# Pair 1's softmax exponential placed after pair 2's copies, and eight identity products instead of twelve ahead of the row list

## The diff under test

The call of `softmax_exp(1)` on ScalarE moves from before the three copies of pair 2's turned queries and keys to behind them. The other pairs' calls stay where they were. On TensorE the run of identity products between the placing products and the list has eight products in place of twelve.

```diff
             for n in range(-4, PAIRS):
                 if n == 0:
                     root_inverse(a, AT_2B, 2, EARLY, T)
-                if n == 1:
-                    softmax_exp(1)
                 if 0 <= n + 1 < PAIRS:
                     turned_queries(n + 1, 0)
                     if n == 0:
                         softmax_exp(0)
                     turned_keys(n + 1)
                     turned_queries(n + 1, 1)
+                if n == 1:
+                    softmax_exp(1)
                 if n + 4 == PAIRS - 1:
                     a.wait_ge(b["shift"], 2)
                 if 0 < n + 4 < PAIRS:
@@
             t.matmul(bank[6][:, 0:E - 1], TOT[:, :], parts["starts"], start=True, stop=True).then_inc(c["placed"], 1)
-            keep_busy(12, 0)
+            keep_busy(8, 0)
             for q in range(N2):
                 if q in (0, 4, 8, 16, 24):
                     t.wait_ge(c["steps"], (0, 4, 8, 16, 24).index(q) + 1)
```

## The program it belongs to

```python
def _L0_attn_ref(x, W_dkv, W_uk, W_uv, W_dq, W_uq, W_qr, W_kr, W_out, ...):
    c_kv = x @ W_dkv
    ...
    key_c = (c_kv @ W_uk)[bi, idx].reshape(B_, L_, kk, N_HEAD, D_HEAD)
    value = (c_kv @ W_uv)[bi, idx].reshape(B_, L_, kk, N_HEAD, D_HEAD)
    query_c = ((x @ W_dq) @ W_uq).reshape(B_, L_, N_HEAD, D_HEAD)
    query_r = _pope(...)            # softplus, then a rotation by position
    key_r = _pope(...)
    scores = (einsum(q_c, k_c) + einsum(q_r, key_r)) * scale
    attn = jax.nn.softmax(scores, axis=-1)
    out = einsum(attn, v)
    return out.transpose(0, 2, 1, 3).reshape(B_, L_, N_HEAD * D_HEAD) @ W_out

def _L0_ffn_ref(x, w_router, w_gate, w_up, w_down):
    probs = softmax(xf @ w_router.T)
    topw, topi = jax.lax.top_k(probs, 2)
    topw = topw / sum(topw)
    # every row: sum over its two experts of topw * down(silu(gate) * up)

x = x + _L0_xattn_ref(ctx_1024, ctx_1024, _layernorm(x), ...)
x = x + _L0_attn_ref(_layernorm(x), ...)
x = x + _L0_ffn_ref(_layernorm(x), ...)
```

## Baseline

| what | before |
|---|---|
| time, median of 3 runs | 445.99 us (444.79 to 447.88) |
| profiled execution: time, span | 444.27 us, 442.4 us |
| TensorE busy | 395.7 us (89%) |
| VectorE, ScalarE, GpSimd busy | 317.5, 312.5, 231.3 us |
| granted clock of TensorE, whole span | 0.966 of full |
| granted clock, 261.4 to 264.8, 264.8 to 269.1, 269.1 to 271.7 us | 1.00, 0.60, 1.00 |
| granted clock, 324.6 to 329.9, 329.9 to 331.3, 331.3 to 335.3 us | 0.50, 0.91, 1.00 |
| latent attention, one turn of the pipeline from 271.7 us on | 6.60 us |

### One profiled run, no edit

The page is one execution under the profiler, slowest core; times in us unless marked ns, Lnnn a source line. Parts: engine busy times, 40 slices in busy tenths (PEclk is TensorE's granted clock), DMA queues, the critical chain, the costliest instruction groups (busy, mean ns, idle before and its releaser), DMA issues. The chain is left out here.

```text
span 442.4 us, 13987 instructions
## 1 busy us (share of the span) xinstructions
PE 395.7 (89%) x4106; PEld 317.0 (72%) x4106; DVE 317.5 (72%) x939; ACT 312.5 (71%) x892; POOL 231.3 (52%) x445
## 2 busy tenths in 40 slices
PE   2889999999999999999997859998887999999930
PEld 2467777777777777777765646677687999999930
DVE  5567887888888888878875675888975565555636
ACT  4478888898888898888886676743214777777524
POOL 0735656556556556566542156782004777775530
PEclk9999999999999999999999998999958999999995
DMA  6234333321333111111000000000200221111026
GB/s 179 75 85 136 102 89 90 100 85 45 96 89 92 45 36 46 37 36 47 25 3 1 0 1 0 3 1 1 96 1 25 56 55 50 54 50 45 30 74 242
DMA packets 21201, 25.67 MB, mean 58 GB/s; under 512 B 4464, under 2 KB 17712, under 8 KB 21040
## 3 DMA queue, kind: packets, MB, share of 16 engines
q1 hardware_dynamic: 18688, 21.04, 16.3%
q0 software_dynamic: 2048, 4.20, 3.2%
q10 hardware_dynamic: 432, 0.02, 0.1%
HBM read 21.05 MB, written 4.19 MB: 57 GB/s over the span
## 5 line engine op out<-in xcount | busy, mean ns | idle before, releaser
L430 ACT ACTIVATE PR<-PS,nmax 128x257 f32<-128x257 f32 x256 | 118.0, 474 | 25.6 <-DVE nmax L620 25.5
L620 DVE TENSOR_REDUCE nmax<-PS 128x1 f32<-128x257 f32 x256 | 91.0, 417 | 36.3 <-PE PS L951 36.3
L958 PE MATMUL PS<-I,PR 128*128 128x128 f32 x512 | 66.4, 273 | 0.0
L1168 PE MATMUL PS<-XGT,GU 128*128 (+1 forms) x468 | 59.8, 279 | 0.0
L958 PEld LDWEIGHTS PS<-I,PR 128*128 128x128 f32 x512 | 58.0, 141 | 0.3 <-issue 0.3
L1168 PEld LDWEIGHTS PS<-XGT,GU 128*128 128x128 f32 x468 | 56.6, 196 | 0.0
L306 POOL TENSOR_TENSOR O<-OM 128x64 f32<-128x64 f32 x64 | 20.4, 319 | 67.1 <-DVE OM L640 67.1
L378 POOL DMA_INDIRECT XG<-x_table,IDX x32 | 30.7, 959 | 44.6 <-DVE IDX L850 35.2
L430 ACT ACTIVATION_READ_ACCUMULATOR PR<-PS,nmax 128x1 f32 x256 | 52.0, 203 | 0.0
L951 PE MATMUL PS<-KV,QM 32*128 32x257 f32 x512 | 45.8, 427 | 1.9 <-ACT PR L430 1.2
L301 POOL TENSOR_TENSOR CR<-CR,CL 128x256 f32<-128x256 f32 x64 | 39.2, 614 | 10.1 <-DMA CR<-ctxT 10.1
(11 more groups left out here) (192 smaller groups left out, 755.4 us busy)
## 6 DMA issues: line engine op xcount, KB each, us to landing
CR<-ctxT SPq DMA_DIRECT2D x64, 128.0 KB, 2.1
WE<-w_experts SPq DMA_DIRECT2D x8, 576.0 KB, 3.8
Y<-y_table SPq DMA_DIRECT2D x4, 512.0 KB, 4.9
NAMES<-lanes SPq DMA_DIRECT2D x1, 1288.0 KB, 6.1
X<-x SPq DMA_DIRECT2D x4, 256.0 KB, 4.3
x_table<-xe SPq DMA_DIRECT2D x4, 256.0 KB, 2.8
out<-X SPq DMA_DIRECT2D x4, 256.0 KB, 2.3
XG<-x_table,IDX POOLq DMA_INDIRECT x32, 2.6
```

The lines of the kernel that those rows point to most:

```text
L430: a.activation(PR[:, j % 2, gr, 0:S], src, ACT.Exp, bias=bias, accum_out=rsum[:, j % 2, gr:gr + 1]).then_inc(exped, 1)
L620: v.tensor_reduce(nmax[:, gr:gr + 1], bank[gr][:, 0:S], AX.X, ALU.max, negate=True).then_inc(max_ready, 1)
L958: ins = t.transpose(bank[4 + ch][:, 128 * gr:128 * gr + 128], PR[:, j % 2, gr, KC * ch:KC * ch + KC], I128[:, :])
L1168: ins = t.matmul(bank[bk][:, 128 * n:128 * n + 128], GU[:, s % WRING, half + 128 * n:half + 128 * n + 128], XGT[:, bass.ds(tile_of(s, own) ...
```

## Expected

TensorE was taken as the chain's engine, bound by its waits and the clock at which it resumes; 0.95 + 1.6 + 0.6, about 3.1 us off 445.99, gave 442.9 us, range 441.0 to 445.6.

## Measured

New time over old: 0.9875, so faster.

With both edits the kernel takes 440.3 us (median of 4 executions, 439.06 to 440.51), against 445.39 us for the kernel before (4 executions, 443.58 to 447.88): a ratio of 0.9875, 95% interval 0.9844 to 0.9906.

What follows compares the result with a forecast made beforehand.

Steps and rivals of the forecast that it cites:

- the larger part: Pair 1's softmax moved behind pair 2's copies: projection of pair 4 gains 0.95 us by starting earlier, about 1.6 by clock.
- the worth of the eight products: In front of the list: the masks let it start earlier, but only 0.6 us comes through to the gathers.
- the softmax behind the copies: Copies fill ScalarE's idle 1.82 us; pair 4's projection starts some 0.95 us earlier and takes 2.22 us, not 3.91.
- 0.6 us from a shorter run of products ahead of the list: List can start at 330.1 instead of 331.14; VectorE idles only 0.66 us before reading it, so 0.6 us comes through.
- The prediction's 1.5 us for the shorter run itself: Ahead of the list, twelve products are 24 passes in 4.54 us, 0.19 each; eight end 1.5 us earlier, at 329.8.
- the fear that a clock left at half would cost 2 us in the list: If the shorter run leaves the clock at half, the list's 32 passes take 0.19 instead of 0.13 us each: 2 us.

## Afterwards

### Why the prediction was wrong

It forecast 442.9 us, 3.1 us less, and gave a chance of 0.14 to a gain of over 1%; measured were 440.3 us, 5.1 us or 1.25% less. The direction and the mechanism of the larger part were right. The step that failed is the worth of the eight products, and the range ended 0.7 us too high.

- **The main cause of the gain is that TensorE stands still less in two waits, for ScalarE's copies and for the gathered rows, and leaves them at full clock.** Between the two traces 4.30 us are gained, 2.79 of them by the granted clock alone: the projection of pair 4 takes 2.29 us in place of 3.91 (1.62 us), and the stretch from VectorE's reading of the list to the first expert's down product 8.87 in place of 10.04 (1.17 us, the first twelve passes at full clock instead of half; the gathered rows came as late as before). The other 1.51 us are an earlier start of the projection (0.91) and of the list's reading (0.60).
- **Right: the softmax behind the copies, 0.95 us of earlier start and 1.6 us of clock.** Traced: 0.91 and 1.62 (the forecast's 3.91 less 2.22 is 1.69, rounded down). TensorE's second group of turned queries waited for the first of the copies, not for the second as the prediction says; both come earlier. That the slow projection was the clock and not its inputs was shown by seven idle products put into TensorE's pause in the kernel before, the softmax left in its place: the projection started as late as before and took 2.22 us, and the kernel 441.07 us against 444.63.
- **Right: 0.6 us from a shorter run of products ahead of the list.** Traced: 0.60. The list itself started 1.04 us earlier against the placing products and then waited 0.16 us for VectorE's masks; VectorE's idle time of 0.66 us before it reads the list is gone, as foreseen. The prediction's 1.5 us for the shorter run itself were too much: its 16 passes took 3.37 us (3.58 with the eight products alone) in place of 4.54 for 24, whose last passes had been at full clock already. Nor do the 0.6 us always need the shorter run: in the kernel with those seven idle products in TensorE's pause all twelve stood ahead of the list, the clock rose sooner in them, and the stretch from pair 2's scores to the reading of the list was 63.59 us as well.
- **Wrong: that these 0.6 us are all that the eight products bring.** This is the step that failed; the sum had no term for the first expert, where 1.17 us were gained. The prediction followed the list to the gathers and there took the rest as a shift in time; it did not ask at which clock TensorE would meet the gathered rows. In the kernel before the twelve products behind the list ran at full clock, ended early, and TensorE idled 1.76 and 1.00 us before the rows came; its clock was at 0.50 when the first expert began. With eight products ahead of the list, TensorE stood still for 0.16 us inside the list and its clock fell there, as in all three traced executions with eight and in none of the five with twelve; why it fell is not shown. So the twelve products behind the list took 5.41 us in place of 2.86 and covered the first wait, and the first expert ran at 1.00. With the eight products alone the kernel took 442.81 us against 444.63, a ratio of 0.9955, three times the predicted share. Filling that wait in the kernel before, with nineteen products in place of twelve behind the list, gave the same fast first expert and 442.92 us.
- **Wrong: the fear that a clock left at half would cost 2 us in the list.** The clock did fall to 0.50 inside the list: in the first traced execution with both edits 0.6 us after the start of the second sixteen passes, in the second 0.1 us after it. These sixteen took 2.16 us in both, as the first sixteen did at full clock (2.18 and 2.17). The price had been taken from the identity products, which do follow the clock.
- **What the parts are worth together.** Each alone gave about 2.0 us by its ratio (0.9956 and 0.9955; the medians differ by 1.4 and 1.8 us), both 5.1 to 5.5. The product of the two, 0.9911, lies just above the interval of the joint ratio (0.9844 to 0.9906) and inside that of its repetition (0.9831 to 0.9935), so the parts are perhaps more than additive. A reason is seen in the move alone: of its eleven executions, ten on one chip and the eleventh on another, three took 439.5 to 440.1 us and eight 443.0 to 444.1. In a traced execution of each group the projection is fast, and the stretch from the reading of the list to the first down product was 8.97 and 11.47 us, the latter at a granted clock of 0.50 over the first two experts. A further 1.8 us between these two lay in the first 20 us of the kernel, which neither edit touches. With eight products as well, all eight executions took 439.1 to 440.7 us.
- **Why the same program meets either clock.** In those two executions TensorE idled before the gathered rows in nearly the same way (1.65 and 1.10 us in the fast one, 1.76 and 0.99 us in the slow one), so the idle time alone does not decide it. Of the four traced executions in which TensorE idled 1.65 us or more before the first of these rows, the first expert began at half clock in two (the kernel before, one of the move alone) and at full clock in two (the other of the move alone, the kernel with seven idle products in the earlier pause); in the four in which products left at most 0.57 us of that wait it began at full clock. The Trainium skill's page "TensorE: Matmul & The Clock Gate", in its part 1 on the clock gate, says that the window over which the chip watches activity runs freely and does not begin with the kernel. By that rule, the same program can meet it at another point in each execution. The traces agree: the clock rose about 2.6 us after the start of the twelve products ahead of the list in the fast one and about 3.2 us after it in the slow one, and 2.5 us lie between the two in the stretch behind the list.

What stays open: the medians differ by 5.1 and 5.5 us beside 4 and 7 executions of the kernel before, by some 4.4 us against its 27 others (444.63 less 440.2), and the two traces by 4.30 us, counted from pair 2's turned queries. So the missing term of 1.17 us is shown, and the other 0.8 us by which the gain of 5.1 us went beyond the forecast are not found in the two traces. The kernel before scatters from 442.6 to 447.9 us, and its longest executions were not traced; that they lose the rest in the clock as the move alone does is argued, not shown. Nor is it shown why the clock fell inside the list only where eight products stood ahead of it. Nor was it tried whether more than nineteen products behind the list, together with the move, would do as well as eight ahead of it.

### What to carry to other kernels

Where TensorE waits for another engine in front of a long stage, look at the clock at which it leaves the wait, not only at the wait: here 1.62 us and 1.17 us lay in the first products behind waits of 1.0 to 2.4 us. Idle products that fill a wait have to last until the data come; a run that goes faster ends sooner and may lose what it was there for, so follow every later run of them when something ahead of it changes. When one kernel's executions fall into groups, trace one of each and compare stretch by stretch, from the first microseconds on, before putting the difference down to either edit.

### What the runs showed of the hardware that was not expected

- The list's products (128x64, bf16, each with new weights) took 2.17 us for sixteen at a granted clock of 1.00 and 2.16 us for sixteen of which all but the first 0.1 us was at 0.50 (both parts, second traced execution), while 24 passes of the 128x128 identity product took 2.86 us at 1.00 and 5.41 us at 0.50.
- In the kernel before with seven idle products in TensorE's pause at pair 2's turned queries, the clock rose about 1.8 us after the start of the twelve products ahead of the list (the granted clock was 0.68 from 327.0 to 327.5 us and 1.00 after), in the kernel before itself about 3.4 us after their start (0.85 from 330.0 to 330.5 us). The same run of products took 3.77 us in the one and 4.54 us in the other, with nothing changed in it.
